# One step beside every two pieces of the last burst instead of three

## The chip, the cores and the metric

The kernel runs as one program on one core of a Trainium2 chip. The metric is the device time of one execution in microseconds; lower is better.

## What is computed

The input is a batch of 16 graphs with 512 nodes of 128 features, and an adjacency matrix for each. Four layers are applied, each with a residual: an attention over the graph with 8 heads (layer 0), a layer that looks up keys and values in a table of 131072 rows by a product-key search, an attention over the graph with an edge term (layer 1), and a feed-forward part of 30 iterations:

```python
def step(h, _):
    h = h + 0.01 * jnp.tanh(h)
    h = h * jax.nn.sigmoid(h)
    h = _layernorm(h, ln_w, ln_b)
    h = jnp.einsum('bsc,dc->bsd', h, W) + b
    return (h, None)
x, _ = jax.lax.scan(step, x, None, length=N_ITERS)     # N_ITERS = 30
```

The 30 iterations ("steps") of one batch hang on each other, since each reads the result of the one before. The attention of layer 1 computes, for each of 4 tiles of 128 queries and each of 8 heads, scores against 512 keys, adds adjacency times a weight of the head, masks, takes the softmax and multiplies by the values. The output is x after the last residual.

## The kernel before

**The steady part.** The 16 batches run through a pipeline of slots (`periods`), 32 slots for a batch (`SLOTS = TILES * H`), one for each tile and head. A slot carries a head of layer 0 (A), a search and gather, a head of the table layer (C), a head of layer 1 (B) and one step (F) of different batches. Gathers by GpSimd set its pace. When the last batch has had its gathers, its layer 1 and its steps are left, as are the 30 steps of the batch before it (`LASTF`). This is the end of the program, written out by hand after `periods` on each engine.

**The burst.** `burst(1, 1, i)` is called on TensorE, ScalarE and VectorE for `i` in `range(PIECES)`, with `PIECES = SLOTS + 4 = 36`. Piece i does the scores of unit i (unit = tile and head; L529, and the mask as a product, L530), the edge term (L1067) and the negated maximum (L1069) of unit i on VectorE, the exponential of unit i (L795), the transposes of unit i-1 (L490, `ident,pr`) and their copy (L799), and the product with the values of unit i-2 (L534), with its reciprocal and scaling (L1074, L1075). The scores of unit i use the bank of unit i-3, so they wait for its scaling (`bo_ready`). ScalarE makes the masked queries (L791) of unit i+1 at the beginning of its part of piece i. In pieces 10, 18, 26 and 34 (`RDONE`) a finished tile's heads are transposed and copied (L755, L942); one piece later they are projected (L758) and VectorE adds the residual and normalizes (`project_B`, L1326 and L1015 to L1023). In pieces 6, 14 and 22 VectorE makes a mask from an adjacency tile (L1037).

**A step.** It consists of: tanh on ScalarE (L926, `step_tanh`), add on VectorE (L1296, `step_add`), a tanh as the gate's half on ScalarE (L934, `step_gate`), the gate on VectorE (L1301), transposes of h on TensorE (L490, `ident,h`, `step_T`) with their copy on ScalarE (L938, `step_copy`), mean and variance on VectorE (L1309, L1312, `step_norm`), the root on GpSimd (L474, L475, `root`), the product with the weights on TensorE (L735, `step_y`), and the output on VectorE (L1320, `step_out`), four operations of one tile each. The next step's tanh waits for the output.

**The order around the change.** Each engine runs its instructions in the order of its program text and waits on semaphores, so where a part of a step stands among the burst's parts is set by hand. With `OVERLAP = PIECES // 3 = 12`, step m of the batch before last lies in pieces 3m, 3m+1 and 3m+2. In piece 3m: ScalarE's tanh ahead of its burst part, VectorE's add behind its burst part. In piece 3m+1: ScalarE's gate ahead of its burst part and the copy behind it, VectorE's gate and norm behind its burst part, TensorE's transposes of h behind its burst part. In piece 3m+2: TensorE's output products and VectorE's output, each behind its burst part.

**The rounds.** Behind the burst, `SPLIT = ITERS - OVERLAP = 18` full rounds run step OVERLAP+i of the batch before last (chain 0) and step i of the last batch (chain 1) side by side, all four tiles each. Here the gate is one Silu on ScalarE (`step_silu`, L930). Then the last batch is alone, and its remaining `ITERS - SPLIT = 12` steps run as half-width rounds: two halves of two tiles each (chains 2 and 3) side by side. In all, the batch before last has 12 steps in the burst and 18 in full rounds, and the last batch 18 in full rounds and 12 in half-width rounds.

The buffers of the second, third and fourth chain lie in `spare`, which is the gather buffer G, and so the trace names them G.

Of the kernel before, what the change touches and what calls it, by code (L numbers as in the profile page):

```python
# [40 lines left out]
LASTB, LASTF = NB - 1, NB - 2  # L41

PIECES = SLOTS + 4
OVERLAP = PIECES // 3
SPLIT = ITERS - OVERLAP
FIRST, LAST = 3, NB - 1
TAIL = (END + SLOTS - 1) // SLOTS
# [53 lines left out]
def build(nc, a, out):  # L101
# [6 lines left out]
    with ctx:  # L108
# [236 lines left out]
        def rows(t):  # L345
            return t.rearrange("p t c -> p (t c)")
# [74 lines left out]
        def _(gp):  # L421
# [49 lines left out]
            def root(c, i, eps=EPS):  # L471
                lo, w = LO[c], WIDTH[c]
                gp.wait_ge(var_ready[c], rooted(c, i))
                linked(gp.tensor_scalar(va[:, lo:lo + w], mv[:, lo:lo + w, 1], eps, None, ALU.add))  # L474
                gp.tensor_tensor(ya[:, lo:lo + w], va[:, lo:lo + w], power[:, 0:w], ALU.pow).then_inc(root_ready[c], 1)  # L475

            for i in range(OVERLAP):
                root(0, i, 4 * EPS)
            for i in range(SPLIT):
                root(0, OVERLAP + i)  # L480
                root(1, i)
# [5 lines left out]
        def _(pe):  # L487
            def transposes(dst, src, ready, n=TILES):
                for t in range(n):
                    last = pe.transpose(dst[:, part(t)], src[:, part(t)], ident[:])  # L490
                last.then_inc(ready, 1)
# [236 lines left out]
            def step_T(c, i):  # L728
                pe.wait_ge(CHAINS[c][3], BASE[c] + i + 1)
                transposes(PSF[c], rows(H1[c]), CHAINS[c][4], WIDTH[c])  # L730

            def step_y(c, i):
                pe.wait_ge(CHAINS[c][5], BASE[c] + i + 1)
                for t in range(WIDTH[c]):
                    last = pe.matmul(PSF[c][:, part(t)], HT[c][:, part(t)], wf[:], start=True, stop=True)  # L735
                last.then_inc(CHAINS[c][6], 1)
# [13 lines left out]
            for i in range(PIECES):  # L750
                for t in range(TILES):
                    if i == RDONE[t]:
                        end_turn(5 + 2 * t)
                        pe.wait_ge(bo_ready, FROM[1] + H * (t + 1))
                        transposes(turn, oo[1][:, t, :], end_turn_ready, 1)  # L755
                    if i == RDONE[t] + 1:
                        end_turn(6 + 2 * t)
                        pe.matmul(turn[:, 0:P], oT[1][:], w1o[:], start=True, stop=True).then_inc(end_turn_ready, 1)  # L758
                if i == 2:

                    pe.wait_ge(end_turn_used, 4)
                burst(1, 1, i, LASTB)
                if i % 3 == 1:
                    step_T(0, i // 3)
                if i % 3 == 2:
                    step_y(0, i // 3)
            for i in range(SPLIT):
                step_T(0, OVERLAP + i)
                step_T(1, i)
                step_y(0, OVERLAP + i)  # L770
                step_y(1, i)
# [7 lines left out]
        def _(act):  # L779
# [144 lines left out]
            def step_tanh(c, i):  # L924
                act.wait_ge(*given(c, i))
                act.activation(SG[c], HH[c] if i else hn[:], ACT.Tanh).then_inc(CHAINS[c][0], 1)  # L926
# [5 lines left out]
            def step_gate(c, i):  # L932
                act.wait_ge(CHAINS[c][1], BASE[c] + i + 1)
                act.activation(SG[c], H1[c], ACT.Tanh, scale=0.5).then_inc(CHAINS[c][2], 1)  # L934

            def step_copy(c, i):
                act.wait_ge(CHAINS[c][4], BASE[c] + i + 1)
                act.activation(HT[c], PSF[c][:], ACT.Copy).then_inc(CHAINS[c][5], 1)  # L938
# [10 lines left out]
            end_take(4, flat(vv[1]), turn[:])  # L949
            burst(1, 1, -1)  # L950
            for i in range(PIECES):
                if i % 3 == 0:
                    step_tanh(0, i // 3)
                if i % 3 == 1:
                    step_gate(0, i // 3)
                for t in range(TILES):
                    if i == RDONE[t]:
                        end_take(5 + 2 * t, oT[1][:], turn[:, 0:P])
                burst(1, 1, i)
                if i == 1:  # L960

                    act.activation(xf[:], xr[:], ACT.Copy).then_inc(xf_ready, 1)
                if i % 3 == 1:
                    step_copy(0, i // 3)
            for i in range(SPLIT):
                k = OVERLAP + i
                step_tanh(0, k)
# [11 lines left out]
        def _(dve):  # L979
# [55 lines left out]
            def make_mask(g, t, count):  # L1035
                dve.wait_ge(ld_adj[g][t % 2], count)
                dve.tensor_scalar(maskt[g][t % 2][:], adjt[g][t % 2][:], 0.0, (NEG0, NEG1)[g],  # L1037
                                  (ALU.is_le, ALU.is_equal)[g], ALU.mult).then_inc(mask_ready[g], 1)
# [20 lines left out]
            def burst(g, k, i):  # L1059

                units, first = BURST[k], FROM[k]
                if i < len(units):
                    s = i % 3
                    dve.wait_ge(bs_ready, first + i + 1)
                    if g:
                        tile, h = units[i]
                        need(put(dve.scalar_tensor_tensor(out=pr[s][:], in0=adjt[1][tile % 2][:], scalar=we[:, h:h + 1],  # L1067
                                                          in1=SC[s][:], op0=ALU.mult, op1=ALU.add)))
                    dve.tensor_reduce(nm[s][:], (pr if g else SC)[s][:], AX, ALU.max, negate=True).then_inc(bn_ready, 1)  # L1069
                if 0 <= i - 2 < len(units):  # L1070
                    s = (i - 2) % 3
                    tile, h = units[i - 2]
                    dve.wait_ge(ba_ready, first + i - 1)
                    need(put(dve.reciprocal(rr[s][:], rs[s][:])))  # L1074
                    dve.tensor_scalar(oo[g][:, tile, h * HD:(h + 1) * HD], SC[s][:, 0:HD], rr[s][:], None,  # L1075
                                      ALU.mult).then_inc(bo_ready, 1)
# [217 lines left out]
            def step_add(c, i):  # L1294
                dve.wait_ge(CHAINS[c][0], BASE[c] + i + 1)
                dve.scalar_tensor_tensor(out=H1[c], in0=SG[c], scalar=0.01, in1=HH[c] if i else hn[:], op0=ALU.mult,  # L1296
                                         op1=ALU.add).then_inc(CHAINS[c][1], 1)

            def step_gate(c, i):
                dve.wait_ge(CHAINS[c][2], BASE[c] + i + 1)  # L1300
                dve.scalar_tensor_tensor(out=H1[c], in0=SG[c], scalar=1.0, in1=H1[c], op0=ALU.add,  # L1301
                                         op1=ALU.mult).then_inc(CHAINS[c][3], 1)

            def step_norm(c, i):

                lo, w = LO[c], WIDTH[c]
                dve.wait_ge(CHAINS[c][3], BASE[c] + i + 1)
                for t in range(w):
                    a = put(dve.bn_stats(stats[:, lo + t, :], H1[c][:, t, :]))  # L1309
                need(a)  # L1310
                for t in range(w):
                    a = dve.bn_aggr(mv[:, lo + t, :], stats[:, lo + t, :])  # L1312
                a.then_inc(var_ready[c], 1)

            def step_out(c, i):
                lo = LO[c]
                dve.wait_ge(CHAINS[c][6], BASE[c] + i + 1)
                dve.wait_ge(root_ready[c], rooted(c, i))
                for t in range(WIDTH[c]):
                    last = dve.scalar_tensor_tensor(out=HH[c][:, t, :], in0=PSF[c][:, part(t)], scalar=ya[:, lo + t:lo + t + 1],  # L1320
                                                    in1=bf[:], op0=ALU.mult, op1=ALU.add)
                last.then_inc(CHAINS[c][7], 1)
# [16 lines left out]
            for i in range(PIECES):  # L1339
                if i % 3 == 0:  # L1340
                    restart()
                for t in range(1, TILES):
                    if i == H * t - 2:
                        make_mask(1, t, 32 * LASTB + (t // 2 + 1) * 16)
                burst(1, 1, i)
                if i % 3 == 0:
                    step_add(0, i // 3)
                elif i % 3 == 1:
                    step_gate(0, i // 3)
                    step_norm(0, i // 3)  # L1350
                else:
                    step_out(0, i // 3)
                for t in range(TILES):
                    if i == RDONE[t] + 1:

                        dve.wait_ge(xf_ready, NB - 1)
                        project_B(6 + 2 * t, t, CHAINS[1][7] if t == TILES - 1 else None)
# [51 lines left out]
```

## Time and profile before

| | us |
|---|---|
| median of 3 runs | 10834.39 (10831.49 to 10837.73) |
| profiled execution | 10852.64 |
| its span | 10850.8 |
| TensorE busy | 9168.9 (84% of the span) |
| VectorE busy | 8314.4 (77%) |
| ScalarE busy | 6113.3 (56%) |
| GpSimd busy | 7957.7 (73%) |
| mean granted TensorE clock | 0.935 |

The span is what the trace covers, from the first to the last instruction; the profiled execution's own time is 1.8 us more. Engines in rows: PE is TensorE's matmuls, PEld its weight loads, DVE VectorE, ACT ScalarE, POOL GpSimd. L and a number is a line of the kernel before. The granted clock (PEclk) is the share of TensorE's full 2.4 GHz that it was given; 1.00 and 0.50 are the two levels. Matmul records can be missing from a trace, a few per cent of them: of the 32 mask products (L530) of the burst it has 22.

### The profile page before, as it was taken

The numbers are of one execution on the slowest core, as the hardware profiler recorded it, in microseconds if no ns is written. First come the engines' busy times: TensorE is split into PE (matmuls) and PEld (weight loads), VectorE is DVE, ScalarE is ACT, GpSimd is POOL, SyncE is SP. The second block draws the span as 40 slices with busy tenths as digits, with TensorE's granted clock in tenths as the row PEclk, the third lists the DMA queues.
The fourth block names the chain that finished last, engine by engine and source line by source line (L and its number), as shares of the span: only waits on it lengthen the run. The fifth ranks groups of instructions, "written<-read, shape, count | busy, mean of one in ns | idle before, by whom it ended". The sixth has DMA issues, their size and how long they took to land.

```text
span 10850.8 us, 207363 instructions
## 1 busy us (share of the span) xinstructions
PE 9168.9 (84%) x63317; PEld 7932.9 (73%) x63844; DVE 8314.4 (77%) x40151; ACT 6113.3 (56%) x19257; POOL 7957.7 (73%) x8404
## 2 busy tenths in 40 slices
PE   6778888888888888888888888888888888888876
PEld 5667777777777777777777777777777777777765
DVE  5556678888787878878788787878878788787767
ACT  3445555555555555655555555555655555565544
POOL 5777777777777777777777777777777777777732
PEclk8888999999999999999999999999999999999987
DMA  3333333333333333333333333333333333333310
GB/s 95 110 109 108 112 109 107 111 109 108 110 110 109 108 111 108 110 109 109 110 109 109 109 110 109 108 111 108 109 110 110 108 110 111 107 109 109 105 55 3
DMA packets 441870, 1136.57 MB, mean 105 GB/s; under 512 B 134864, under 2 KB 162000, under 8 KB 440656
## 3 DMA queue, kind: packets, MB, share of 16 engines
q0 software_dynamic: 393216, 1074.27, 34.4%
q1 hardware_dynamic: 47568, 49.04, 1.5%
q8 instruction: 533, 8.73, 0.3%
q14 instruction: 553, 4.53, 0.1%
HBM read 1118.57 MB, written 4.19 MB: 103 GB/s over the span
## 4 chain that ended last, share of the span: by engine, by line
POOL 67%; issue 23%; PE 6%; ACT 3%; DVE 1%; POOLq 0%; another core or an unknown queue 0%; DMA 0%; DVEq 0%; ACTq 0%
POOL G L457 66%; ACT dg L847 1%; PE bank L615 1%; PE bank L617 1%; PE bank L490 1%; PE bank L735 1%; PE bank L529 0%; ACT prT L842 0%; PE bank L697 0%; PE bank L651 0%; PE bank L534 0%; DVE G L1320 0%; ACT pr L838 0%; ACT sg L872 0%; ACT hT L903 0%
## 5 line engine op out<-in xcount | busy, mean ns | idle before, releaser
L457 POOL DMA_INDIRECT G<-in_table,row x8192 | 7866.5, 960 | 2555.6 <-issue 2496.1
L615 PE MATMUL bank<-dg,G 128*128 128x128 f32 x16384 | 3485.5, 297 | 547.8 <-issue 450.5
L617 PE MATMUL bank<-G,dg 128*128 128x128 f32 x16384 | 3423.7, 293 | 0.0
L615 PEld LDWEIGHTS bank<-dg,G 128*128 128x128 f32 x16384 | 2766.6, 212 | 690.0 <-issue 569.6
L617 PEld LDWEIGHTS bank<-G,dg 128*128 128x128 f32 x16384 | 2751.0, 211 | 0.0
L847 ACT ACTIVATE dg<-ident,wt 128x128 f32<-128x128 f32 x8192 | 2497.2, 399 | 0.0
L842 ACT ACTIVATE prT<-bank 128x512 f32<-128x512 f32 x1494 | 755.3, 538 | 1463.5 <-PE bank L490 1462.8
L529 PE MATMUL bank<-kT,qz 128*128 128x512 f32 x2048 | 1070.8, 605 | 77.5 <-ACT qz L833 38.5
L534 PE MATMUL bank<-vv,prT 128*128 128x16 f32 x8192 | 1006.0, 264 | 44.3 <-ACT prT L842 44.3
L534 PEld LDWEIGHTS bank<-vv,prT 128*128 128x128 f32 x8192 | 969.7, 194 | 90.9 <-ACT prT L842 69.2
L697 PE MATMUL bank<-VV,prT 128*128 128x128 f32 x2560 | 473.3, 321 | 518.8 <-ACT prT L842 518.8
L697 PEld LDWEIGHTS bank<-VV,prT 128*128 128x128 f32 x2560 | 365.4, 211 | 616.4 <-ACT prT L842 616.2
L1148 DVE TENSOR_REDUCE nm<-bank 128x1 f32<-128x512 f32 x1014 | 585.1, 577 | 297.4 <-remote 293.2
L920 ACT ACTIVATE ocT<-bank 128x128 f32<-128x128 f32 x512 | 142.2, 278 | 1183.4 <-PE bank L490 1183.4
L490 PE MATMUL bank<-ident,pr 128*128 128x128 f32 x5376 | 788.4, 278 | 14.8 <-ACT pr L838 10.8
L1152 DVE SCALAR_TENSOR_TENSOR h<-sg,hh 128x512 f32<-128x512 f32 x406 | 281.2, 693 | 650.1 <-ACT sg L872 646.5
L490 PEld LDWEIGHTS bank<-ident,pr 128*128 128x128 f32 x5376 | 653.7, 150 | 38.5 <-issue 18.9
L838 ACT ACTIVATE pr<-bank,nm 128x512 f32<-128x512 f32 x1014 | 612.6, 604 | 103.9 <-DVE nm L1148 101.6
L651 PE MATMUL bank<-KT,qs 128*128 128x512 f32 (+3 forms) x1024 | 413.6, 486 | 296.3 <-ACT qs L879 295.8
L1239 DVE RECIPROCAL rr<-rs 128x1 f32<-128x1 f32 x1494 | 166.5, 150 | 567.9 <-ACT pr L838 565.7
L1268 DVE TENSOR_TENSOR hit<-hit,bank 128x864 f32<-128x864 f32 x512 | 539.8, 1054 | 53.6 <-DVE hit L1264 0.5
L1280 DVE TENSOR_REDUCE rowf<-hit 128x16 f32<-128x864 f32 x512 | 534.9, 1045 | 3.4
(220 smaller groups left out, 15127.5 us busy)
## 6 DMA issues: line engine op xcount, KB each, us to landing
G<-in_table,row POOLq DMA_INDIRECT x8192
adjA<-in_adj SPq DMA_DIRECT2D x64, 256.0 KB, 2.8
adjB<-in_adj SPq DMA_DIRECT2D x64, 256.0 KB, 2.9
xin<-in_x SPq DMA_DIRECT2D x16, 256.0 KB, 4.0
x<-in_x SPq DMA_DIRECT2D x16, 256.0 KB, 3.5
out_y<-xo SPq DMA_DIRECT2D x15, 256.0 KB, 2.6
G<-in_pkq SPq DMA_DIRECT2D x1, 512.0 KB, 7.1
G<-in_pkk SPq DMA_DIRECT2D x1, 512.0 KB, 8.1
```

The source lines that it names most:

```text
L457: gp.indirect_dma_start(out=G[i][:, j, :], out_offset=None, in_=a["table"][:, :], in_offset=bass.IndirectOffsetOnAxis(ap=row[i][:, j:j + 1 ...
L490: last = pe.transpose(dst[:, part(t)], src[:, part(t)], ident[:])
L529: pe.matmul(dst, q, kT[g][:], start=True, stop=False)
L534: last = pe.matmul(dst, probs[:, part(kt)], vv[g][:, kt, h * HD:(h + 1) * HD], start=kt == 0, stop=kt == TILES - 1)
L615: pe.matmul(psK, G[i][:, j, 0:D], dg[:, j, :], start=j == 0, stop=j == TOPK - 1, skip_group_check=True)
L617: last = pe.matmul(psV, dg[:, j, :], G[i][:, j, D:2 * D], start=False, stop=j == TOPK - 1, skip_group_check=True)
L697: last = pe.matmul(psC, prT[2][:, part(kt)], VV[:, part(h * TILES + kt)], start=kt == 0, stop=kt == tile)
L838: act.activation(pr[g][:, 0:cols], src, ACT.Exp, bias=nm[g][:], accum_out=rs[g][:]).then_inc(pr_ready[g], 1)
L842: act.activation(prT[g][:, 0:cols], SC[g][:, 0:cols], ACT.Copy).then_inc(ptsb_ready[g], 1)
L847: last = act.activation(dg[:, j, :], ident[:], ACT.Copy, scale=wt[i][:, j:j + 1])
L1148: dve.tensor_reduce(nm[g][:], src, AX, ALU.max, negate=True).then_inc(nm_ready[g], 1)
L1268: b = put(dve.tensor_tensor(hit[:], hit[:], candp.rearrange("p (j c) -> p j c", j=1) .to_broadcast([P, TOPK, NC]), ALU.mult))
```

## The change

`OVERLAP` becomes `PIECES // 2 = 18` and with it `SPLIT` becomes 12. Step m of the batch before last now lies in pieces 2m and 2m+1. In the even piece lie ScalarE's tanh and gate, both ahead of its burst part, and its copy behind it; VectorE's add, now ahead of its burst part, and the gate and norm behind it; TensorE's transposes of h behind its burst part. In the odd piece lie TensorE's output products and VectorE's output, each behind its burst part. The batch before last has 18 steps in the burst and 12 in full rounds; the last batch 12 in full rounds and 18 in half-width rounds. The number and the size of the operations are otherwise the same.

```diff
 PIECES = SLOTS + 4
-OVERLAP = PIECES // 3
+OVERLAP = PIECES // 2
 SPLIT = ITERS - OVERLAP
@@ TensorE
                 burst(1, 1, i, LASTB)
-                if i % 3 == 1:
-                    step_T(0, i // 3)
-                if i % 3 == 2:
-                    step_y(0, i // 3)
+                if i % 2 == 0:
+                    step_T(0, i // 2)
+                else:
+                    step_y(0, i // 2)
@@ ScalarE
             for i in range(PIECES):
-                if i % 3 == 0:
-                    step_tanh(0, i // 3)
-                if i % 3 == 1:
-                    step_gate(0, i // 3)
+                if i % 2 == 0:
+                    step_tanh(0, i // 2)
+                    step_gate(0, i // 2)
@@
-                if i % 3 == 1:
-                    step_copy(0, i // 3)
+                if i % 2 == 0:
+                    step_copy(0, i // 2)
@@ VectorE
+                if i % 2 == 0:
+                    step_add(0, i // 2)
                 burst(1, 1, i)
-                if i % 3 == 0:
-                    step_add(0, i // 3)
-                elif i % 3 == 1:
-                    step_gate(0, i // 3)
-                    step_norm(0, i // 3)
+                if i % 2 == 0:
+                    step_gate(0, i // 2)
+                    step_norm(0, i // 2)
                 else:
-                    step_out(0, i // 3)
+                    step_out(0, i // 2)
```

## Rows read from the trace of the kernel before

**Rows 1.** Windows: stretch, length, busy PE PEld DVE ACT POOL, PEclk, DMA share, GB/s

```profile
10489.70:10647.90 158.20, 125.77 (x626) 95.21 (x636) 106.14 (x334) 72.62 (x168) 15.30 (x24) 0.79 0.02 6
10662.60:10779.90 117.30, 75.91 (x384) 67.42 (x385) 92.66 (x418) 58.68 (x96) 40.25 (x64) 0.74 0.00 1
10788.00:10838.40 50.40, 31.11 (x132) 22.63 (x132) 35.59 (x154) 25.54 (x67) 20.42 (x44) 0.65 0.02 6
```

**Rows 2.** List of waits, 10490 to 10655: us in total, times, longest

```profile
PE bank L490 <- DVE h L1301: 17.0, 12, 3.3
```

**Rows 3.** Timeline of TensorE: start, us, instruction; pieces at the upper clock

```profile
10602.94 1.10 PE L529 MATMUL bank<-kT,qz 128*128 128x512 f32 x2 [0.76 <-DVE oo L1075]
...
10604.53 0.96 PE L534 MATMUL bank<-vv,prT 128*128 128x16 f32 x8
...
10606.76 0.66 PE L490 MATMUL bank<-ident,h 128*128 128x128 f32 x4 [1.26 <-DVE h L1301]
...
10607.36 1.02 PE L529 MATMUL bank<-kT,qz 128*128 128x512 f32 x2
...
10610.88 1.02 PE L529 MATMUL bank<-kT,qz 128*128 128x512 f32 x2
```

**Rows 4.** Timeline of TensorE: pieces partly or wholly at the lower clock

```profile
10594.25 0.66 PE L490 MATMUL bank<-ident,h 128*128 128x128 f32 x4 [1.26 <-DVE h L1301]
...
10594.75 1.62 PE L529 MATMUL bank<-kT,qz 128*128 128x512 f32 x2
...
10599.71 1.02 PE L529 MATMUL bank<-kT,qz 128*128 128x512 f32 x2
...
10619.93 1.12 PE L490 MATMUL bank<-ident,h 128*128 128x128 f32 x4 [3.26 <-DVE h L1301]
...
10620.84 1.92 PE L529 MATMUL bank<-kT,qz 128*128 128x512 f32 x2
...
10627.24 1.06 PE L529 MATMUL bank<-kT,qz 128*128 128x512 f32 x1
```

**Rows 5.** Timeline of VectorE and ScalarE beside the pieces of group 3

```profile
10601.07 0.63 ACT L926 ACTIVATE sg<-hh 128x512 f32<-128x512 f32 x1 [1.44 <-DVE hh L1320]
...
10602.72 0.68 DVE L1296 SCALAR_TENSOR_TENSOR h<-sg,hh 128x512 f32<-128x512 f32 x1
...
10604.30 0.75 DVE L1067 SCALAR_TENSOR_TENSOR pr<-adjB,we,bank 128x512 f32<-128x512 f32 x1 [0.90 <-PE bank L530]
...
10606.02 0.68 DVE L1301 SCALAR_TENSOR_TENSOR h<-sg,h 128x512 f32<-128x512 f32 x1
...
10610.86 1.13 DVE L1320 SCALAR_TENSOR_TENSOR hh<-bank,ya,bf 128x128 f32<-128x128 f32 x4 [0.41 <-PE bank L735]
```

**Rows 6.** Timeline of VectorE: first and last operation of one projected tile

```profile
10614.49 0.29 DVE L1326 TENSOR_TENSOR xr<-bank,xg 128x128 f32<-128x128 f32 x1
...
10617.21 0.35 DVE L1023 TENSOR_SCALAR hn<-xr,mv,ya 128x128 f32<-128x128 f32 x1
```

**Rows 7.** Timeline: scores of piece 2, start of piece 32, the last two outputs

```profile
10495.69 0.70 PE L529 MATMUL bank<-kT,qz 128*128 128x512 f32 x1
...
10635.74 0.81 PE L490 MATMUL bank<-ident,pr 128*128 128x128 f32 x4
...
10640.00 1.12 DVE L1320 SCALAR_TENSOR_TENSOR hh<-bank,ya,bf 128x128 f32<-128x128 f32 x4 [1.46 <-PE bank L735]
...
10647.91 1.12 DVE L1320 SCALAR_TENSOR_TENSOR hh<-bank,ya,bf 128x128 f32<-128x128 f32 x4 [2.65 <-PE bank L735]
```

**Rows 8.** Timeline of TensorE: full rounds 2 and 18, half-width rounds 1 and 12

```profile
10662.62 0.66 PE L490 MATMUL bank<-ident,h 128*128 128x128 f32 x4 [2.48 <-ACT h L930]
...
10779.90 1.11 PE L490 MATMUL bank<-ident,h 128*128 128x128 f32 x4 [2.62 <-ACT h L930]
...
10788.08 0.77 PE L490 MATMUL bank<-ident,G 128*128 128x128 f32 x4 [2.60 <-ACT G L930]
...
10838.43 1.26 PE L490 MATMUL bank<-ident,G 128*128 128x128 f32 x4 [1.48 <-ACT G L930]
```

## The prediction

> **What bounds the kernel now.** I read the busy time by stage first, because the change touches only the last 360 us. The steady part of the kernel ends at about 10480 us of the span and is untouched. What follows has three stages: the burst (36 pieces, with 12 steps of the batch before last beside them), 18 rounds in which one step of each of the last two batches runs side by side, and 12 rounds in which the last batch runs alone in two halves. In the burst TensorE is busy for 125.8 of 158.2 us and VectorE for 106.1 [rows 1], so neither is full. The list of waits says why: TensorE waits 17.0 us in 12 waits, one for each step, for VectorE's gate (h, L1301) [rows 2]. The burst is a loop over three engines, and its pace is a chain of short operations.
>
> The timeline of TensorE shows the loop. Where its clock is at the upper level (granted clock 1.00, which is 2.4 GHz), a piece without work of a step on TensorE takes 3.23 us from scores to scores (10599.71 to 10602.94), the piece with the step's output products 3.52 us (10607.36 to 10610.88), and the transpose of h comes after an idle gap of about 1.26 us in which TensorE waits for VectorE's gate (10606.76) [rows 3, 4]. After such a gap the clock often falls: the scores behind the transpose of 10594.25 take 1.62 us where others take 1.02, and that piece lasts 4.96 us (10594.75 to 10599.71) [rows 3, 4]. At the lower level (1.2 GHz) throughout, after a gap of 3.26 us, it lasts 6.40 us (10620.84 to 10627.24) [rows 4].
>
> From the scores of piece 2 to the start of piece 32 the burst takes 10635.74 - 10495.69 = 140.05 us for 30 pieces [rows 7], so 14.0 us for each group of three. Three projections of a finished tile lie in it, each a run of VectorE operations as from 10614.49 to 10617.21 + 0.35, or 3.1 us [rows 6].
>
> **The change part by part.** (1) *The rounds.* Full rounds take (10779.90 - 10662.62) / 16 = 7.33 us, half-width rounds (10838.43 - 10788.08) / 11 = 4.58 us [rows 8]. The change moves six steps of the batch before last into the burst. So six full rounds go, and six half-width rounds come (the last batch still needs 30 steps, and only 12 of them now lie beside the other batch): 6 x (7.33 - 4.58) = 16.5 us less. Both kinds are loops of the same engines in the same order as before. GpSimd's two small operations a step (L474, L475) move along and have nothing else beside them. The one store of the batch before last comes some 6 us earlier (37.5 later by the burst, 6 x 7.33 earlier by the rounds) and nobody waits for it. No queue of SP is moved past, and the only DMAs in the stretch, the two adjacency tiles, hang on the burst's own maxima.
>
> (2) *The burst's piece pairs.* I work out a pair from rows at the upper clock first, with time 0 at the scores of the even piece. Its output of the step before starts on VectorE at 0 and ends at 1.1 (10610.86, 1.13 us) [rows 3, 5]. ScalarE's tanh takes 0.63 and the add (L1296) 0.68 us [rows 5]; with some 0.05 at each handing over, the add ends at 2.50. This is the new place of the add: it used to run behind the burst's maxima, under TensorE's next scores, and cost nothing. Now VectorE's queue stands behind it: the edge term, the maximum, the reciprocal and the scaling of the heads. Today the edge term starts when the mask product is done, 10604.30 - 10602.94 = 1.4 after the scores [rows 3, 5]. Under the change it starts at 2.50. From edge term to gate are 10606.02 - 10604.30 = 1.72 us, from the gate to the transpose of h 0.74, and from there to the next scores 0.6 (10606.76 to 10607.36, of which 0.1 is a transpose of heads that most pieces lack) [rows 3, 5]. That makes 2.50 + 1.72 + 0.74 + 0.5 = 5.5 us for the even piece. The odd piece is the one with the output products, 3.5 us. A pair is 9.0 us at the upper clock. Of its own price the wait for tanh and add is 2.5 - 1.4 = 1.1 us.
>
> (3) *The clock.* In the even piece TensorE has ended the heads at 2.5 (10602.94 to 10604.53 + 0.96) and has the transpose of h at 5.0: a gap of 2.4 us in every pair, where today there is one of 1.26 in every three pieces [rows 3]. Today's gaps differ in what follows: after one of 1.26 us the next piece took 3.52 us, after another 4.96, and after 3.26 us 6.40 [rows 3, 4]. In the full rounds a gap of this size comes in every round of 7.33 us, and their granted clock is 0.74; the burst's is 0.79 [rows 1]. I take the granted clock of the new burst to be near 0.74 too. The odd piece is bounded by TensorE, so it pays in full: 4.96 to 6.40. The even piece pays less: its scores (1.92 us at the lower clock) are done before the add at 2.50, and only the heads, which the reciprocal waits for, can come later than VectorE wants them. I bound its loss by half of the odd piece's 6.40 - 3.52, so it takes 5.5 to 6.9. Bounds for a pair are 9.0 us and 6.4 + 6.9 = 13.3 us. With one stretch at the lower clock it is 4.96 + 5.5 = 10.5, with a longer one about 11.6. I take 11.0, between the two, as neither should dominate.
>
> The Trainium skill ("TensorE: Matmul & The Clock Gate", "HAM oscillation — how this bites in real kernels") has a rule that speaks for the change: the clock only goes back when TensorE rests for long between its matmuls, longer than any gap worked out here. By that rule the pairs would stay at the upper clock and take 9.0 us. The trace does not agree: a gap of 1.26 us, at 10594.25, already had the slower scores behind it [rows 4].
>
> (4) *The ends.* Pieces 2 to 31 are 15 pairs: 15 x 11.0 = 165. The three projections at pieces 11, 19 and 27 now all fall in odd pieces, ahead of the add. Each puts 3.1 us on VectorE, of which the 0.6 of the tanh wait is hidden: 2.5 each, plus a clock that is sure to be low afterwards, so 7 to 12 in all; I take 8. At the start the first transpose of h now stands ahead of the scores of piece 1: the first scores of piece 2 come about 1.6 us later. In the four last pieces two whole steps run nearly alone, where today it is one and a third: a lone step took 10647.91 - 10640.00 = 7.9 us and the stretch from piece 32 to the last output 12.2 us [rows 7]; two steps make 15.5, or 3 more. The masks (L1037) are at pieces 6, 14 and 22, all even, ahead of the add, and lie under the tanh wait.
>
> **Sum.** Burst: 165 + 8 + 1.6 + 3 - 140.05 = +37.5 us. Rounds: -16.5. Together +21 us. The profiled execution took 10852.64 us (span 10850.8 and 1.8 around it), so it becomes 10873.6; the median of the runs is 10834.39, 18.3 lower, and I apply the same difference to it: 10855.4 us. In general the change is 15 x pair + projections - 152, so a pair of 9.66 us (with 7 us of projections) is where it neither gains nor loses. About 0.2% (21.7 us) is what a measurement of this kernel can tell from no change, and the forecast lies just at it.
>
> **The rivals.** *A: a step costs what it costs now.* Today a step beside three pieces costs 14.0 - 3 x 3.23 = 4.3 us, clock and projections included. If the wait for the tanh is hidden by scores that are late anyway, a pair is 6.5 + 4.3 = 10.8 with the projections in it, and the burst changes by 162 + 4.6 - 140.05 = +26.5. With -16.5 that is +10 us, 10844. For it: at the lower clock the scores alone take 1.92 us [rows 4] of the 2.50 until the add has ended. Against it: today's add costs nothing, the new one stands in the loop. Chance 0.25.
>
> *B: the clock stays up.* Pair 9.0, projections 7: 135 + 7 - 152 = -10 us, 10824. This is the rival that is faster than before; it decides for a pair under 9.66. For it speaks the rule above and the piece of 10607.36, which kept the upper clock after a gap [rows 3]. Against it speak the other gaps [rows 4]. Chance 0.07.
>
> *C: the clock stays down.* This is the rival on the slower side. The gap of every pair meets a clock that has not yet risen, as after 10619.93, and the pair is 12.2 or more: 183 + 12 - 152 = +43 us, 10877; with 13.3 it would be +60. It decides from a pair of 11.05, where with 8 us of projections the loss passes 0.2%. For it: 2.4 us of gap in each 9 to 11 us, and the half-width rounds, with gaps of this size, run at 0.65 [rows 1]. Against it: between the gaps TensorE works for 8 us without a pause, more than in any round. Chance 0.15.
>
> *D: the change does not do what it says*, because the moved steps find no room and the pieces simply lengthen by a whole lone step (7.9 us): a pair of 6.5 + 7.9 = 14.4 would be +72 or more. The schedule above hides most of a step under the piece, so I fold it into C. A gain over 0.2% would need a pair under 8.2, less than the upper-clock schedule allows: 0.03, for what I overlook.
>
> **How the numbers follow.** The forecast (pair 10.7 to 11.8, +16 to +33 us) has 0.50, about half of it on either side of the 21.7 us. Same: 0.26 + 0.25 (A) + 0.07 (B) = 0.58. Slower: 0.24 + 0.15 (C) = 0.39. Faster: 0.03. The range leaves out B and the unforeseen gain below, and most of C above: from +4 to +41 us, 10838 to 10875.
>
> **What the profile would show.** Half-width rounds 18 times at 4.6 us and full rounds 12 times at 7.3 show part 1; transposes of h every two pieces, with VectorE's edge term directly behind L1296 in even pieces and TensorE idle 2 us or more before the transpose of h, shows part 2; a granted clock of 0.72 to 0.77 over the burst shows part 3. The burst from first scores to last output should go from 158 to about 196 us. If the clock stays at 0.79 or above and the pair is 10.5, A or B is right. I am wrong if the even pieces start their edge term without waiting for the add, if ScalarE's order (gate ahead of the exponential) makes a new wait, or if the rounds change their pace because they enter at another clock.

## The result and the profile after

The changed kernel takes 10854.1 us (median of 20 runs, 10846.4 to 10865.5), the kernel before 10837.4 (median of 20 runs, 10829.8 to 10848.7): ratio 1.0016, 95% interval 1.0010 to 1.0022, or 11 to 24 us slower. The profiled execution took 10862.29 us with a span of 10860.3, where that of before had 10850.8.

The stretch of the burst (first scores to last output), that of the full rounds (2 to 12) and that of the half-width rounds (1 to 18) answer to rows 1. The columns are the same.

```profile
10484.20:10672.70 188.50, 133.88 (x708) 98.19 (x708) 127.73 (x419) 84.82 (x186) 22.80 (x36) 0.80 0.02 5
10687.50:10760.90 73.40, 47.38 (x241) 42.02 (x241) 58.03 (x262) 36.61 (x60) 25.13 (x40) 0.74 0.00 1
10769.10:10848.00 78.90, 51.13 (x204) 37.16 (x204) 54.97 (x238) 39.57 (x102) 31.50 (x68) 0.59 0.01 4
```

The burst takes 188.5 us instead of 158.2 [rows 1], 30.3 more. Its granted clock is 0.80, as good as before; the prediction had 0.74. What lies behind it, from the last output to the end of the span, went from 10850.8 - 10647.9 = 202.9 to 10860.3 - 10672.7 = 187.6 us, 15.3 less. So the end of the program costs 15.0 us more. The span grew by 9.5 only, because in this execution the burst began 5.5 us earlier (10484.2 against 10489.7), in a part that no edit touches. Such shifts are larger from run to run than the effect, so below I measure each kernel's end by itself, beside its ratio.

The list of waits of the burst (us in total, times, longest), answering to rows 2:

```profile
PE bank L490 <- DVE h L1300: 52.1, 17, 5.0
...
DVE pr L1066 <- PE bank L530: 32.2, 16, 2.2
...
ACT sg L934 <- DVE h L1295: 19.7, 17, 3.2
...
DVE h L1295 <- ACT sg L926: 9.4, 14, 1.4
```

TensorE's wait for the gate has grown from 17.0 us in 12 waits to 52.1 in 17. ScalarE's gate (L934) waits for the add 17 times, 19.7 us in all. Both are the new order.

The timeline of TensorE, answering to rows 3, 4 and 7: the scores of piece 2, a plain pair, the transposes of h behind a projection, and the start of piece 32.

```profile
10492.06 1.02 PE L529 MATMUL bank<-kT,qz 128*128 128x512 f32 x2
...
10503.16 1.03 PE L529 MATMUL bank<-kT,qz 128*128 128x512 f32 x2
...
10504.68 0.96 PE L534 MATMUL bank<-vv,prT 128*128 128x16 f32 x8
...
10508.25 1.11 PE L490 MATMUL bank<-ident,h 128*128 128x128 f32 x4 [2.61 <-DVE h L1300]
...
10509.15 1.92 PE L529 MATMUL bank<-kT,qz 128*128 128x512 f32 x2
...
10513.47 1.03 PE L529 MATMUL bank<-kT,qz 128*128 128x512 f32 x2
...
10551.98 1.12 PE L490 MATMUL bank<-ident,h 128*128 128x128 f32 x4 [5.02 <-DVE h L1300]
...
10656.85 0.66 PE L490 MATMUL bank<-ident,pr 128*128 128x128 f32 x4
```

The pair from 10503.16 to 10513.47 takes 10.31 us: 5.99 for the even piece, 4.32 for the odd. The heads end at 10505.64, and then TensorE rests 2.61 us. The transposes of h behind that gap (1.11 us instead of 0.66) and the scores (1.92 instead of 1.02) are at the lower clock. By the end of the odd piece the scores are back at 1.03. Measured from transposes of h to transposes of h, this pattern stands in every pair from piece 2 to piece 31: plain pairs take 10.3 to 10.8 us. Behind a projection the gap is 4.8 to 5.0 us and the pair 12.7 to 12.9. From piece 2 to piece 32 are 164.8 us, where before had 140.05 [rows 7].

VectorE and ScalarE in the same even piece, answering to rows 5:

```profile
10503.36 1.12 DVE L1319 SCALAR_TENSOR_TENSOR hh<-bank,ya,bf 128x128 f32<-128x128 f32 x4 [0.42 <-PE bank L735]
...
10504.52 0.63 ACT L926 ACTIVATE sg<-hh 128x512 f32<-128x512 f32 x1 [0.58 <-DVE hh L1319]
...
10505.18 0.69 DVE L1295 SCALAR_TENSOR_TENSOR h<-sg,hh 128x512 f32<-128x512 f32 x1 [0.69 <-ACT sg L926]
...
10505.79 0.74 DVE L1066 SCALAR_TENSOR_TENSOR pr<-adjB,we,bank 128x512 f32<-128x512 f32 x1
...
10507.29 0.72 ACT L795 ACTIVATE pr<-pr,nm 128x512 f32<-128x512 f32 x1 [0.46 <-DVE nm L1068]
...
10507.51 0.68 DVE L1300 SCALAR_TENSOR_TENSOR h<-sg,h 128x512 f32<-128x512 f32 x1
```

Here the new wait is seen: tanh starts 0.04 after the output, the add 0.03 after the tanh, and the edge term directly behind the add, 2.63 us after the scores. Before it followed the mask product after 1.4 [rows 3, 5]. ScalarE's gate now waits for the add ahead of the exponential (L795), but the exponential then still waits 0.46 us for VectorE's maximum: ScalarE's new order makes a wait, and it is not what holds up this piece.

The last three outputs, and the rounds (full rounds 2 and 12, half-width rounds 1 and 18), answering to rows 7 and 8:

```profile
10656.82 1.12 DVE L1319 SCALAR_TENSOR_TENSOR hh<-bank,ya,bf 128x128 f32<-128x128 f32 x4 [0.53 <-PE bank L735]
...
10664.82 1.12 DVE L1319 SCALAR_TENSOR_TENSOR hh<-bank,ya,bf 128x128 f32<-128x128 f32 x4 [1.46 <-PE bank L735]
...
10672.69 1.12 DVE L1319 SCALAR_TENSOR_TENSOR hh<-bank,ya,bf 128x128 f32<-128x128 f32 x4 [2.65 <-PE bank L735]
```

```profile
10687.51 0.66 PE L490 MATMUL bank<-ident,h 128*128 128x128 f32 x4 [2.48 <-ACT h L930]
...
10760.89 1.12 PE L490 MATMUL bank<-ident,h 128*128 128x128 f32 x4 [2.62 <-ACT h L930]
...
10769.08 0.77 PE L490 MATMUL bank<-ident,G 128*128 128x128 f32 x4 [2.60 <-ACT G L930]
...
10848.01 1.02 PE L490 MATMUL bank<-ident,G 128*128 128x128 f32 x4 [2.21 <-ACT G L930]
```

A full round takes (10760.89 - 10687.51) / 10 = 7.34 us as before, a half-width round (10848.01 - 10769.08) / 17 = 4.64, a little more than the 4.58 of [rows 8].

### The profile page after: what moved, and what is told of

Read it like the earlier page. It is cut to its first block, busy times and chain, and to the rows that moved or that the text cites. A ratio compares the mean times of both kernels' runs of the same rounds, so it can differ in the third digit from the quotient of the medians.

```text
span 10860.3 us, 207938 instructions
## 1 busy us (share of the span) xinstructions
PE 9192.6 (85%) x63844; PEld 7917.4 (73%) x63844; DVE 8316.3 (77%) x40163; ACT 6117.2 (56%) x19275; POOL 7951.2 (73%) x8416
## 4 chain that ended last, share of the span: by engine, by line
POOL 67%; issue 23%; PE 6%; ACT 3%; DVE 1%; POOLq 0%; DMA 0%; DVEq 0%; another core or an unknown queue 0%; ACTq 0%
POOL G L457 66%; ACT dg L847 1%; PE bank L615 1%; PE bank L617 1%; PE bank L490 1%; PE bank L735 1%; ACT prT L842 0%; PE bank L529 0%; PE bank L697 0%; PE bank L651 0%; PE bank L534 0%; DVE hh L1319 0%; ACT pr L838 0%; DVE G L1319 0%; ACT sg L872 0%
```

## The experiments

All eight kernels compute the whole reference. "The end" is the time from the first scores of the burst to the transposes of the last half-width round, taken in the one profiled execution of each kernel; the burst is counted to 6.8 us before the first full round's transposes, which is the last output in both kernels (and the same distance in the others). "By ratio" is the ratio to the kernel before, times 10837.

| kernel | steps in burst | burst us | end us | end against before | by ratio |
|---|---|---|---|---|---|
| before | 12 | 158.2 | 348.7 | | |
| changed | 18 | 188.5 | 363.8 | +15.1 | +17 |
| fill2 | 18 | 164.1 | 339.0 | -9.7 | -9 |
| mid | 18 | 184.7 | 359.7 | +11.0 | +15 |
| first24 | 12 | 164.0 | 355.0 | +6.3 | +10 |
| every4 | 9 | 144.5 | 343.8 | -4.9 | +2 |
| fillmid | 18 | 154.9 | 330.1 | -18.6 | -16 |
| fillb | 12 | 136.6 | 328.0 | -20.7 | -22 |
| rounds_b | 12 | 136.7 | 315.2 | -33.5 | -33 |
| rounds_m | 18 | 155.9 | 319.0 | -29.7 | -28 |

**fill2: hold the clock up in the changed kernel.** The matmuls go into a bank that nobody reads any more.

```diff
+            def warm(n):
+                for _ in range(n):
+                    pe.matmul(bank[7][:], ident[:], kT[1][:], start=True, stop=True)
@@ TensorE, burst
                 if i % 2 == 0:
+                    if i >= 2:
+                        warm(4 if i - 2 in RDONE else 2)
                     step_T(0, i // 2)
```

> The changed kernel with spare matmuls of 128x512 on TensorE (into a bank that nobody reads any more) in the gap of each even piece behind its heads: two of them, four where a projection lengthens the gap. Theory (the loop of the engines gives 9.0 us for a pair, and the drop of TensorE's clock after the gap adds the other 1.4): the clock stays up, a plain pair takes 9.0 to 9.2 instead of 10.4, the time is 15 to 20 us below the changed kernel, so within 4 us of the kernel before. Rival (the pace is set by the loop alone, or the clock falls in any case): no gain, and where the clock is low the two matmuls outlast the gap, so the pair takes 11 us or more and the time is 10 us or more above the changed kernel.

Measured: 10824.24 us (11 runs), ratio to before 0.9992 (0.9983 to 1.0001). The burst, in the columns of rows 1:

```profile
10468.40:10632.50 164.10, 144.26 (x777) 97.02 (x788) 127.51 (x419) 84.81 (x186) 22.79 (x36) 0.98 0.02 6
```

Its granted clock is 0.98. By ratio the kernel is 9 us below the kernel before, with an interval from 18 below to 1 above; it is clearly faster than the changed kernel. TensorE in one pair:

```profile
10503.61 1.03 PE L529 MATMUL bank<-kT,qz 128*128 128x512 f32 x2
...
10505.95 1.96 PE L740 MATMUL bank<-kT,ident 128*128 128x512 f32 x4
...
10508.70 0.66 PE L490 MATMUL bank<-ident,h 128*128 128x128 f32 x4 [0.79 <-DVE h L1306]
...
10509.19 1.02 PE L529 MATMUL bank<-kT,qz 128*128 128x512 f32 x2
...
10512.60 1.05 PE L529 MATMUL bank<-kT,qz 128*128 128x512 f32 x2
```

The spare matmuls take 1.96 us and leave a gap of 0.79. The transposes take 0.66 and the scores 1.02: the upper clock. The pair from 10503.61 to 10512.60 is 8.99 us, of which 0.11 is a transpose of heads; plain ones have 8.88 throughout. So the loop of the engines makes 8.9 us, close to the 9.0 worked out in the prediction, and the clock adds 1.5. The rival falls. The gain is larger than the theory's: the drain and the pairs with a projection (11.3 to 11.5 instead of 12.7 to 12.9) gain too.

**mid: take the wait off the edge term.** VectorE's add goes between the edge term and the maximum; in the last pieces, which have no edge term, it stays first (that line is left out below).

```diff
@@ VectorE, burst(g, k, i, between)
-                        need(put(dve.scalar_tensor_tensor(out=pr[s][:], ...)))
+                        c = put(dve.scalar_tensor_tensor(out=pr[s][:], ...))
+                        if between:
+                            between()
+                        need(c)
@@ VectorE, pieces
-                if i % 2 == 0:
-                    step_add(0, i // 2)
-                burst(1, 1, i)
+                burst(1, 1, i, (lambda: step_add(0, i // 2)) if i % 2 == 0 else None)
```

> The changed kernel with VectorE's add of the even piece moved from ahead of the edge term to between edge term and maximum, so that the edge term no longer waits for tanh and add. Theory (VectorE's order in the even piece sets when the transposes of h start): they start about 4.6 us after the scores instead of 5.1, a plain pair takes 9.9 to 10.0, the time is 5 to 7 us below the changed kernel, about 10 us above the kernel before. Rival (only the clock matters, and a shorter even piece is given back in the odd one): the pair stays at 10.3 or more and the time within 2 us of the changed kernel.

Measured: 10851.62 us (11 runs), ratio 1.0014 (1.0005 to 1.0023). The burst and five consecutive transposes of h on TensorE:

```profile
10480.60:10665.30 184.70, 137.97 (x697) 105.35 (x708) 126.92 (x418) 83.07 (x186) 22.78 (x36) 0.78 0.02 5
```

```profile
10494.74 0.66 PE L490 MATMUL bank<-ident,h 128*128 128x128 f32 x4 [1.74 <-DVE h L1305]
...
10502.84 0.66 PE L490 MATMUL bank<-ident,h 128*128 128x128 f32 x4 [1.82 <-DVE h L1305]
...
10511.14 1.10 PE L490 MATMUL bank<-ident,h 128*128 128x128 f32 x4 [2.03 <-DVE h L1305]
...
10520.92 0.66 PE L490 MATMUL bank<-ident,h 128*128 128x128 f32 x4 [1.83 <-DVE h L1305]
...
10530.71 0.66 PE L490 MATMUL bank<-ident,h 128*128 128x128 f32 x4 [1.74 <-DVE h L1305]
```

The first intervals are 8.1 and 8.3 us: the shorter loop is real. Then come 9.8 and 9.8, and later up to 11.3. The granted clock of the burst is 0.78 where the changed kernel has 0.80. Of some 0.7 us for each of 15 pairs, 3.8 us for the whole burst are left (188.5 to 184.7). Each side was half right: the order of VectorE sets the loop, and the clock takes most of what it gives. The time alone can't tell this kernel from the changed one.

**first24: crowd the steps, add none.** OVERLAP is 12 again; the pieces of the changed kernel carry a step only while i < 24.

```diff
-OVERLAP = PIECES // 2
+OVERLAP = PIECES // 3
@@ every engine's pieces, in the same way
-                if i % 2 == 0:
+                if i < 2 * OVERLAP and i % 2 == 0:
```

> Only the crowding, without the added steps: the 12 steps of the kernel before lie beside the first 24 pieces, two pieces each, in the new order; the last 12 pieces carry none; 18 full and 12 half-width rounds as before. Theory (a step costs about the same beside two pieces, 10.4 - 2 x 3.25 = 3.9 us, as beside three, about 3.6; the loss comes from the six added steps being dearer than what a full round costs above a half-width one, 2.75 us): 0 to 7 us above the kernel before. Rival (crowding makes all steps dear, and the 12 old ones carry most of the loss): 15 us or more above the kernel before.

Measured: 10846.83 us (11 runs), ratio 1.0009 (1.0000 to 1.0018).

```profile
10480.40:10644.40 164.00, 119.93 (x624) 87.37 (x634) 107.27 (x338) 73.81 (x169) 15.21 (x24) 0.82 0.02 6
```

The burst takes 164.0 us, 5.8 more than before. The time, 10 us above before with an interval from 0 to 19, is above what the theory gave and below the rival's 15; the end, 6.3 us more, is inside the theory. So by this split, of the changed burst's 30.3 us some 6 are the crowding of twelve steps, and 24.5 the six added ones, 4.1 us each. The larger part is the added steps. The split is rough: with no step behind piece 23, first24 also saves the nearly lone step that ends the burst of before.

**every4: move steps the other way.** One step beside four pieces, the parts at i % 4 equal to 0, 1 and 2.

```diff
-OVERLAP = PIECES // 3
+OVERLAP = PIECES // 4
@@ every engine's pieces, in the same way
-                if i % 3 == 1:
-                    step_T(0, i // 3)
-                if i % 3 == 2:
-                    step_y(0, i // 3)
+                if i % 4 == 1:
+                    step_T(0, i // 4)
+                if i % 4 == 2:
+                    step_y(0, i // 4)
```

> The other direction: one step beside every four pieces, 9 steps in the burst, 21 full and 9 half-width rounds, the order inside a step as in the kernel before. Theory (a step in the burst costs 3.6 us or more, moved to the rounds 2.75): three steps out of the burst give back 11 to 13 us and cost 8, so 2 to 5 us below the kernel before. Rival (a step beside several pieces costs only its own part of TensorE's and VectorE's time, some 1.4 us, and the clock would fall anyway): 4 us above the kernel before.

Measured: 10835.50 us (11 runs), ratio 1.0002 (0.9993 to 1.0011): no difference, neither the gain nor the rival's loss can be read from it.

```profile
10472.80:10617.30 144.50, 114.84 (x590) 85.94 (x600) 95.41 (x292) 66.36 (x159) 11.64 (x18) 0.83 0.02 6
```

The burst is 13.7 us shorter, 4.6 for each step taken out, and the rest of the end 8.8 us longer, 2.9 for each. The end is 4.9 us shorter, as the theory had it, but the time doesn't confirm it. The rival's price of 1.4 us a step is not what the burst shows.

**fillmid and fillb: the change at the upper clock, with the better order, and the kernel before at the upper clock.** fillmid is fill2 and mid together. fillb is the kernel before with:

```diff
                 if i == 2:
                     pe.wait_ge(end_turn_used, 4)
+                if i == 12:
+                    warm(3)
                 burst(1, 1, i, LASTB)
                 if i % 3 == 1:
+                    warm(3 if i == 28 else 1)
                     step_T(0, i // 3)
```

> The changed kernel with both: the spare matmuls in the gaps of the even pieces, and VectorE's add between edge term and maximum. With the clock held up, the shorter loop can no longer be given back. Theory: a plain pair takes 8.1 to 8.3 us instead of 8.88 with the spare matmuls alone, so 8 to 11 us less than that kernel, about 20 us below the kernel before. Rival (the pair is bound by something else than VectorE's order, such as ScalarE's exponential): 8.8 us a pair and no gain over the spare matmuls alone.

> The kernel before with spare matmuls of 128x512 on TensorE in the gaps of its burst: one ahead of each group of h transposes, three ahead of the scores of piece 12 and of the transposes of piece 28, where a projection lengthens the gap. Theory (the clock costs the kernel before 2 us in each group of three pieces as well): a group takes 11.1 us instead of 13 to 14, the time falls by 15 to 22 us, and then the change has lost at the upper clock too: 5 to 10 us between this kernel and the changed one with spare matmuls. Rival (the clock hurts the new order alone, and all of the change's loss is the clock): at most 5 us below the kernel before, and not below the changed kernel with spare matmuls.

Measured: fillmid 10820.34 us (11 runs), ratio 0.9985 (0.9976 to 0.9994); fillb 10816.41 (11 runs), ratio 0.9980 (0.9971 to 0.9989). The profiled execution of fillb took 10851.12 us, 35 more than the median of its runs. Its burst begins at 10508.9, 19 to 42 us later than in the other kernels, so what it took longer lies ahead of the burst, and I use its end all the same. The bursts, first fillmid, with three of its transposes of h:

```profile
10466.80:10621.70 154.90, 143.53 (x777) 97.10 (x788) 126.14 (x418) 83.14 (x186) 22.79 (x36) 0.98 0.02 6
```

```profile
10479.87 0.66 PE L490 MATMUL bank<-ident,h 128*128 128x128 f32 x4
...
10487.97 0.66 PE L490 MATMUL bank<-ident,h 128*128 128x128 f32 x4
...
10496.28 0.65 PE L490 MATMUL bank<-ident,h 128*128 128x128 f32 x4 [0.22 <-DVE h L1311]
```

Then fillb, and four of its transposes of h:

```profile
10508.90:10645.50 136.60, 119.76 (x660) 83.54 (x670) 105.57 (x334) 72.58 (x168) 15.31 (x24) 0.95 0.02 7
```

```profile
10514.38 0.66 PE L490 MATMUL bank<-ident,h 128*128 128x128 f32 x4 [0.21 <-DVE h L1308]
...
10525.23 0.66 PE L490 MATMUL bank<-ident,h 128*128 128x128 f32 x4 [0.31 <-DVE h L1308]
...
10536.36 0.66 PE L490 MATMUL bank<-ident,h 128*128 128x128 f32 x4 [0.31 <-DVE h L1308]
...
10547.33 0.66 PE L490 MATMUL bank<-ident,h 128*128 128x128 f32 x4 [0.31 <-DVE h L1308]
```

fillmid's pairs take 8.1 to 8.3 us, 0.7 less than fill2's, and its burst is 9.2 us shorter: with the clock held, the better order is no longer given back. In fillb a group of three pieces without a projection takes 10.8 to 11.1 us, and the burst 136.6 instead of 158.2. The rival of fillb falls: the clock cost the kernel before 21.6 us in its burst, nearly as much as the changed one (188.5 - 164.1 = 24.4). The clock is therefore about 3 us of the change's loss in the burst, and 4 by the end (24.8 - 20.7). With the clock held in both, the changed kernel (fill2) is still 11.0 us behind by the end, 13 by ratio, a little more than the 5 to 10 expected. The intervals of these two times just overlap, so it is the end that carries this reading.

**rounds_b and rounds_m: the clock held in the rounds too.** To fillb, and to fillmid:

```diff
             for i in range(SPLIT):
+                warm(2 if i else 4)
                 step_T(0, OVERLAP + i)
@@
             for i in range(SPLIT, ITERS):
+                warm(1)
+                pe.matmul(bank[7][:, 0:256], ident[:], kT[1][:, 0:256], start=True, stop=True)
                 step_T(2, i)
```

> The kernel before with spare matmuls in the gaps of the burst, and in the rounds too: two of 128x512 in each full round (four in the first), one of 128x512 and one of 128x256 in each half-width round. Theory (the rounds run at the lower clock for half of the time, and their products and transposes lie on the chain): a full round takes 6.4 to 6.7 us instead of 7.33, a half-width round 4.1 to 4.4 instead of 4.6, so 14 to 20 us less than with the burst's spare matmuls alone. Rival (the clock stays low for part of each round whatever is put in, or the spare matmuls outlast the gap): rounds as long as before or longer, no gain.

> The changed kernel with spare matmuls in burst and rounds, and with the add between edge term and maximum: 18 steps in the burst, 12 full and 18 half-width rounds, all at the upper clock. Theory (at the upper clock a step beside two pieces costs 8.2 - 6.5 = 1.7 us and one beside three 11.1 - 9.8 = 1.3, both less than a full round costs above a half-width one, some 2.2): within 5 us of the kernel before with the same spare matmuls, on either side. Rival (the drain at the end of the burst and the projections, which all fall on VectorE's critical queue here, outweigh it): 5 us or more above that kernel.

Measured: rounds_b 10804.32 us (7 runs), ratio 0.9970 (0.9959 to 0.9982); rounds_m 10811.32 (11 runs), ratio 0.9974 (0.9965 to 0.9983). Burst, full rounds and half-width rounds of rounds_b:

```profile
10474.80:10611.50 136.70, 119.88 (x661) 83.52 (x672) 105.49 (x334) 72.56 (x168) 15.28 (x24) 0.95 0.02 7
10625.80:10734.70 108.90, 86.24 (x448) 59.36 (x448) 93.42 (x417) 58.30 (x96) 40.18 (x64) 0.94 0.00 1
10741.50:10789.90 48.40, 37.91 (x176) 23.52 (x176) 35.55 (x154) 25.08 (x66) 20.36 (x44) 0.96 0.02 6
```

The same of rounds_m:

```profile
10482.60:10638.50 155.90, 144.35 (x778) 98.06 (x790) 126.14 (x418) 83.12 (x186) 22.79 (x36) 0.97 0.02 6
10652.50:10720.10 67.60, 53.14 (x281) 36.34 (x281) 58.45 (x262) 36.44 (x60) 25.12 (x40) 0.95 0.00 1
10726.80:10801.70 74.90, 58.09 (x273) 35.80 (x273) 55.16 (x239) 38.90 (x102) 31.46 (x68) 0.98 0.01 4
```

The full rounds of rounds_b take 108.9 / 16 = 6.81 us instead of 7.33 and the half-width ones 4.41 instead of 4.58; most full rounds have 6.58 and about one in four 7.4 to 7.5. The gain over fillb is 12.8 us by the end, a little under the 14 to 20 expected. rounds_b is the fastest kernel here, 20 to 44 us below before by its interval, and it has the steps where the kernel before has them. rounds_m is 3.9 us behind it by the end, inside the 5 us of the theory; their times don't tell them apart. For each of the six steps the burst of rounds_m is (155.9 - 136.7) / 6 = 3.2 us longer and its rounds are 2.6 us shorter, so with the clock held everywhere a moved step still doesn't pay.

## Why the prediction was right, and where it missed

The forecast was 21 us more, with at most 0.2% of change as the likeliest outcome; measured were 17 us more, with an interval from 11 to 24 (15.1 in the end). The range held it, and the direction too. Step by step:

*The rounds (-16.5).* The profile has 187.6 - 202.9 = -15.3. Full rounds held their 7.34; the half-width ones came out at 4.64 for 4.58, which is 1.2 us over 18 rounds.

*The pair at the upper clock (9.0).* fill2 shows 8.88. That the edge term waits for tanh and add was right (2.63 us after the scores for 2.50), and fillmid takes back 0.7 of the 1.1 us it was priced at: the add itself stays in VectorE's queue, now behind the edge term.

*The clock's share of a pair (2.0, so 11.0).* This is the mis-sized term. Plain pairs took 10.3 to 10.8. The 15 pairs and three projections took 164.8 us where I had 173: the projections are about 2.5 us each, near my 8 for the three, and the rest is 10.5 a pair, below the 10.7 to 11.8 to which I gave a chance of 0.50. I had put the value between one stretch at the lower clock (10.5) and a longer one (11.6); it was the first. That the sum for one stretch (4.96 + 5.5) came out is in part luck, as both halves were off: the odd piece took 4.32 us in the pair shown, 4.05 to 4.77 in all, under the 4.96 that I had as its least, and the even one 5.99. The granted clock of 0.74, read across from the full rounds, was wrong as well: 0.80. Between its gaps the burst keeps TensorE at work for 7.7 us, where a full round has it at work for 4.9; that this is why the clock is higher is not shown.

*The ends (+1.6 and +3).* The first scores of piece 2 came 10492.06 - 10484.19 = 7.87 us after the first scores instead of 5.97, so +1.9. From piece 32 to the last output it was 15.8 us instead of 12.2, so +3.7. The two steps there took 8.0 and 7.9 us, the price of a lone step as read.

Together: -8.2 for pairs and projections, +1.0 for the ends and +1.2 for the rounds make 15.0 of the 21.

*The rivals.* A (a step costs what it costs now, 10844) had a pair of 10.8 with the projections in it; measured is 11.0 (164.8 / 15). Its argument, that the add's wait is hidden by late scores, fell: the edge term followed the add directly, and at the even piece the scores were at the upper clock. B (the clock stays up) fell: the Trainium skill ("TensorE: Matmul & The Clock Gate", "HAM oscillation — how this bites in real kernels") would leave the clock alone for gaps so short, and the trace does not agree, with transposes of 1.11 us behind 2.61 us of rest in plain pairs. Its number was good nevertheless: with the clock held by spare matmuls the changed kernel came out 9 us below before, for the 10 worked out. C and D did not come about; the clock rose again in every odd piece. One argument for C was misread: the half-width rounds do not have gaps of the new burst's size, their gaps run from 1.48 to 2.60 us [rows 8] and are 1.76 on average.

The prediction said that with a granted clock of 0.79 or above and a pair of 10.5, A or B would be right. Both came about, and A has indeed the better price for a step: with the projections in it a pair was 11.0, where A had 10.8 and the forecast 11.5. The end's 15.1 lies about midway between A's 10 and the forecast's 21, and the 17 us by ratio are nearer the forecast, so the size hardly chooses between them. The mechanism does: the wait for the add is in the loop.

The prediction gave the clock too much room as a cause. It named the drop after the gap as what makes the pairs dear. That is true for a pair, but the kernel before paid nearly the same sum in its burst. The loss of the change is the loop: a step moved into the burst costs 4 to 5 us at the granted clock, and about 3 us with clock and order at their best ((154.9 - 136.6) / 6), while taking it out of a full round and putting it into a half-width one gives back 2.5 to 2.9. Left open is whether fewer steps than twelve would gain (every4's end says so, its time doesn't).

## What to carry to other kernels

Work put beside other work is not free because each engine has idle time: where short operations hand over between engines, price a moved step by what it adds to that loop, and compare it with what leaves the other place. Put an operation that waits for another engine behind one that can already run, not at the head of the queue. Where TensorE rests in every round of a loop, as here for 1.3 to 2.6 us, look at its granted clock first: matmuls without a reader in the gap gave 33 us here, more than any placement of the steps.

## What the runs showed of the hardware that I had not expected

A gap of 2.5 to 2.6 us in a loop of 10.3 us lowered TensorE's clock in every pair up to piece 31, and two matmuls of 128x512, 1.96 us together, that left a gap of 0.79, kept it at 0.98 of full speed. Shortening the loop without filling the gap (mid) came with a granted clock of 0.78 for 0.80 and with irregular pairs, 8.1 to 11.3 us. In this burst the shorter chain was worth 3.8 us while the clock was free to fall, and 9.2 with the clock held (fill2 to fillmid).
